# Score products issued in two pairs with a wait each, and eight instead of nine pieces of the final norm beside the expert tiles

### What does this kernel compute?

```python
# x: (4, 1024, 256) float32; 16 heads of 16 + 8 (rope) columns, 8 experts, 2 for each token
scores = clip(einsum('bhqd,bhkd->bhqk', Q, K), -80, 80)
weights = softmax(where(causal, scores, -inf) / sqrt(24))
x = layernorm(x + (weights @ V).reshape(B, S, 256) @ W_O)
p, e = top_k(softmax(x @ Wg), 2)
moe = sum over k of p[k] * (relu(x @ W1[e[k]] + b1[e[k]]) @ W2[e[k]] + b2[e[k]])
x = layernorm(x + moe)
```

### Which lines change?

The four score products of a step become two pairs. Each pair waits for its own place and signals by itself. Of the 16 final pieces 8 instead of 9 are worked on between the tiles, and 6 instead of 7 output pieces are sent ahead of the wait for the last stores.

```diff
-EARLY = 9
+EARLY = 8
 STATS_AT = {THIRD + 5 + i + (i > 3): i for i in range(EARLY)}
 RSTDS_AT = {at + 1: i for at, i in STATS_AT.items() if at + 1 < MOE_TILES}
...
-LAST_BEHIND = 7
+LAST_BEHIND = 6
...
-                    slots_free(SCORES_AT[b, u], 2)
                     for j in range(4):
+                        if j % 2 == 0:
+                            slots_free(SCORES_AT[b, u + j // 2], 1)
                         rows = slice(QUAD * j, QUAD * (j + 1))
                         mm = nc.tensor.matmul(scores[:, SCORES_AT[b, u + j // 2] % S_SLOTS, j % 2, o:CHUNK],
                                               heads[rows, g % 2, 1, kt * P:(kt + 1) * P],
                                               heads[rows, g % 2, 0, c * CHUNK + o:(c + 1) * CHUNK],
                                               start=True, stop=True)
-                    mm.then_inc(s_qk, 2)
+                        if j % 2 == 1:
+                            mm.then_inc(s_qk, 1)
```

### Where does the old version spend its time?

One profiled execution on the slowest core, in us unless ns is written; L12 is line 12 of the kernel. 1 busy time (PEld: TensorE's weight loads), 2 busy tenths in 40 slices (PEclk: granted clock), 3 DMA queues, 4 the chain that ended last, 5 costly groups with the idle time before them and its releaser, 6 DMA issues.

```text
span 807.7 us, 18837 instructions
## 1 busy us (share of the span) xinstructions
PE 750.1 (93%) x5787; PEld 432.6 (54%) x5787; DVE 503.8 (62%) x1502; ACT 465.9 (58%) x881; POOL 278.9 (35%) x444
## 2 busy tenths in 40 slices
PE   6898999999999999999999888999999999999970
PEld 3322333433333433333433223889999999999970
DVE  1575665687776677866777897547663333333675
ACT  2668658657767667677567577343344343433544
POOL 2132131131266131256231267123554222222454
PEclk9999999999999999999999999999999999999995
DMA  6001900000013000011100012866889877778846
GB/s 167 1 2 30 336 2 2 1 1 15 17 44 115 25 2 2 27 40 68 53 1 2 2 47 75 295 209 193 249 281 288 273 234 221 211 211 270 262 148 228
DMA packets 61761, 93.89 MB, mean 116 GB/s; under 512 B 10272, under 2 KB 32640, under 8 KB 61536
## 3 DMA queue, kind: packets, MB, share of 16 engines
q1 hardware_dynamic: 53792, 73.74, 30.4%
q0 software_dynamic: 6480, 17.83, 5.8%
q10 hardware_dynamic: 1392, 1.12, 0.5%
HBM read 69.45 MB, written 23.22 MB: 115 GB/s over the span
## 4 chain that ended last, share of the span: by engine, by line
PE 76%; DVE 8%; ACT 5%; issue 5%; POOL 2%; DMA 2%; SPq 1%; DVEq 0%; ACTq 0%; POOLq 0%
PE scores L733 16%; PE scores L819 14%; PE scores L831 14%; PE acc L753 12%; ACT p_sb L867 4%; PE scores L665 4%; PE misc L682 3%; DVE p_sb L1160 2%; PE misc L659 2%; PE scores L806 2%; PE misc L670 2%; PE misc L639 1%; POOL expert_in_scratch L1429 1%; PE misc L634 1%; DVE fst L1343 1%
## 5 line engine op out<-in xcount | busy, mean ns | idle before, releaser
L867 ACT ACTIVATE p_sb<-scores 128x1024 f32<-128x1024 f32 (+3 forms) x384 | 295.2, 816 | 139.8 <-PE scores L733 139.7
L1160 DVE TENSOR_SCALAR p_sb<-p_sb 128x1024 f32<-128x1024 f32 (+3 forms) x384 | 228.6, 609 | 99.3 <-ACT p_sb L867 95.9
L1410 POOL TENSOR_SCALAR_AFFINE_SELECT p_sb<-p_sb 128x256 f32<-128x256 f32 x256 | 111.4, 449 | 295.6 <-DVE p_sb L1160 295.4
L733 PE MATMUL scores<-heads 32*128 32x512 f32 (+3 forms) x1536 | 178.1, 532 | 22.2 <-ACT p_sb L867 19.1
L753 PE MATMUL acc<-p_sb,v_aug 128*17 128x512 f32 (+3 forms) x1536 | 161.0, 491 | 0.2 <-POOL p_sb L1410 0.2
L968 ACT ACTIVATE x_t<-scores,b_t 128x128 f32<-128x128 f32 x284 | 81.3, 368 | 103.3 <-PE scores L819 102.7
L831 PE MATMUL scores<-w_sb,x_t 128*128 x568 | 134.2, 379 | 0.0
L1456 POOL DMA_INDIRECT expert_out_scratch<-x_in,dest x71 | 70.1, 987 | 175.4 <-DVE dest L1321 107.5
L733 PEld LDWEIGHTS scores<-heads 32*128 32x128 f32 x1536 | 62.0, 183 | 102.1 <-ACT p_sb L867 66.6
L831 PEld LDWEIGHTS scores<-w_sb,x_t 128*128 128x128 f32 x568 | 102.5, 190 | 11.1
L1328 DVE TENSOR_TENSOR x_t<-scores,b_sb 128x256 f32<-128x256 f32 x71 | 30.2, 425 | 122.7 <-PE scores L831 115.6
(11 more groups left out here) (178 smaller groups left out, 709.0 us busy)
## 6 DMA issues: line engine op xcount, KB each, us to landing
w_sb<-in_L_ffn_W_dram SPq DMA_DIRECT2D x32, 512.0 KB, 4.9
heads<-in_L_ffn_W_dram SPq DMA_DIRECT2D x23, 512.0 KB, 4.9
v_aug<-in_L_ffn_W_dram SPq DMA_DIRECT2D x12, 512.0 KB, 4.1
z<-in_L_ffn_W_dram SPq DMA_DIRECT2D x12, 512.0 KB, 4.3
kr<-expert_in_scratch SPq DMA_DIRECT2D x36, 130.0 KB, 2.9
latent<-expert_in_scratch SPq DMA_DIRECT2D x35, 130.0 KB, 3.5
p_sb<-expert_out_scratch SPq DMA_DIRECT2D x16, 256.0 KB, 3.8
out_dram<-p_sb SPq DMA_DIRECT2D x16, 256.0 KB
```

What stands on the lines that cost most here:

```text
L733: mm = nc.tensor.matmul(scores[:, SCORES_AT[b, u + j // 2] % S_SLOTS, j % 2, o:CHUNK], heads[rows, g % 2, 1, kt * P:(kt + 1) * P], heads[r ...
L867: nc.scalar.activation(p_sb[:, u % P_SLOTS, :, o:CHUNK], scores[:, SCORES_AT[b, u] % S_SLOTS, :, o:CHUNK], ACT.Exp, scale=SCALE).then_inc( ...
L1160: nc.vector.tensor_scalar(pp, pp, EXP_LO, EXP_HI, ALU.max, ALU.min).then_inc(s_clip, 1)
L1410: nc.gpsimd.affine_select(out=pp, in_=pp, compare_op=ALU.is_ge, fill=0.0, base=0, pattern=[[0, 2], [1, P]], channel_multiplier=-1).then_in ...
```

### How long did it take before?

| | |
|---|---|
| time, median of 3 | 808.22 us (806.85 to 808.53) |
| the profiled execution: time, span | 809.46 us, 807.7 us |
| PE / DVE / ACT / POOL busy | 93% / 62% / 58% / 35% |

### What was predicted before the run?

During the attention TensorE was taken to set the time, losing mostly the wait for one of three score places. Sum: 808.2 - 11.5 (pairs) - 1.7 (end) = 795.0 us, range 788.5 to 802.5.

### Did it help?

Run time went down by 1.4%.

| | before | after |
|---|---|---|
| time, median of 4 | 808.38 us (806.85 to 809.98) | 797.19 us (796.89 to 799.14) |
| ratio, 95% interval | | 0.9863 (0.9839 to 0.9886) |
| the profiled execution: time, span | 809.46, 807.7 us | 799.14, 797.4 us |

The change made the kernel 11.2 us faster; 795.0 us was forecast. The profiled execution is the slowest of the four after the change; the other three took 796.89 to 797.21 us.

What follows compares the result with a forecast made beforehand.

Steps and rivals of the forecast that it cites:

- The prediction took the waits to stay as many: In each attention step: nothing is added, as many waits and products as before, one more signal.
- A bound on it: Ahead of the score products TensorE was idle for 22.2 us, of which 19.1 us ended with an exponential.
- The step that failed: In the score products: the first pair through some 0.3 us earlier, so the first exponential's place comes back as much earlier.
- The term that was too large: TensorE's wait ahead of the score products: the pairs save 60% of 19.1 us, 11.5 us.
- The reason named for the loss: In some attention steps ScalarE, at 816 ns an exponential and also copying, catches TensorE, so not all 19.1 us is saved.
- The other reason, VectorE: In the last slices of the attention VectorE is 90% busy and would hold the next products.
- The strongest way to the other side: Wait between pairs breaks up four overlapping products, 0.1 us in 192 steps: 19 us lost, about 814 us; slower 0.04.
- The end: Behind the attention: with eight pieces the root comes behind GpSimd's last store of expert rows, saving 1.5 to 2 us.

### Why was the prediction right, and which of its steps was not?

The forecast was 795.0 us, faster; measured were 797.19 us, 11.2 us less than before, where 13.2 were forecast.

**The main cause: TensorE waited for ScalarE to free a place of PSUM, and the pairs shortened that wait.** With the pairs alone the kernel took 799.64 us, 8.1 us less than before. Halving the columns of the exponential in the kernel before took 15.5 us away, and with that short exponential the pairs were worth only about 2.1 us. So what the pairs gain is this wait and nothing else of size. The wait is a loop, seen in the chain of the kernel before: first exponential, restart of TensorE, four products, and again the first exponential, 2.37 us in all.

```profile
35.58 1.03 ACT p_sb L867
36.62 0.14 issue
36.75 1.17 PE scores L733 x8
37.93 0.02 issue
```

In the changed kernel the first pair needs only an older place, and the first exponential needs only the first pair, so that the loop is open; the second pair still waits. Neither half of the edit opens it alone. With a wait for each pair but one signal behind all four products (802.59 us, 5.2 us gained) the loop is still closed and takes 2.25 us; followed step by step through both traces, no step in which TensorE had stood still gained more than 0.13 us. Of the 0.12 us less, 0.09 are a quicker restart: 0.05 us from the end of the exponential to the products instead of 0.14. Two waits stood ahead of the four products, and the trace has 191 separate wait instructions of 51 ns, against 31 with split waits. No run has four products behind a single wait, so the part of the restart is read from the traces and not isolated. The prediction took the waits to stay as many; it did not foresee that an instruction drops out. With a signal for each pair but the waits as before (806.21 us) the gain was 1.5 us, and with both 8.1, 1.4 more than their sum.

TensorE stood still for an exponential in 40 places, in steps in which it has little else to do: in the trace a step of the first batch with 512 columns and two projection products more took 2.90 us in all four kernels, while the three steps behind it, without another job, took 7.10 us before, 6.58 with the waits alone, 7.00 with the signals alone and 6.12 with both. That is why 192 steps yield 8 us.

**A bound on it was read rightly:** the idle time ahead of the score products that ended with an exponential, 19.1 us, is close to the 15.5 us that a shorter exponential takes away, while 3.6 us of it stayed.

**The step that failed: the first pair would be through some 0.3 us before the second.** It took 1.14 us for four products of 512 columns and 0.69 for one of their records to mean that they run one behind the other. They don't: each product has two passes (0.69 and 0.59 us), the four records of one pass start within 20 to 50 ns of each other, and two products by themselves also take 1.13 us. So the early signal alone let the exponential begin 0.03 us sooner, and the first pair, issued early, did not bring the end of the four forward. Issuing and signalling the first pair by itself pays because its exponential can start while the second pair is held back. The Trainium skill, TensorEngine Tiling (Array Packing), Tiling Modes, says that different tiles of the array can execute weight loads and products in parallel. The starts within 20 to 50 ns agree with that.

**The term that was too large: 60% of 19.1 us, 11.5 us, for the pairs.** They gave 8.1 us, 42%. The reason named for the loss, that ScalarE catches TensorE, is what the trace shows: with pairs ScalarE makes five exponentials in 4.89 us without a pause, 0.98 us each, so two of them, a step's share, take 1.96 us there. With exponentials of half the columns the changed kernel came to 788.3 us, 8.9 us less. The other reason, VectorE, wasn't isolated.

**Not foreseen: the idle time moves into the pair.** It fell by 20.6 us in the row, the busy time of the same products rose by 15.0 us. The strongest way to the other side, that the wait between the pairs breaks up the overlap at 0.1 us a step, didn't come: with both places free four products still span 1.14 us. Where the second pair is held back, they span up to 1.75 us, and that falls into time in which TensorE would have stood still.

**The end came as forecast:** 1.7 us were expected from one piece less between the tiles, and it gave 1.9 us (805.89 us with it alone). The last store of expert rows now follows TensorE's last product by 1.87 instead of 3.97 us. In the two profiled executions, whose spans differ by 10.3 us, the kernel gained 9.2 us until the last exponential and 2.4 behind the last product, and 1.2 us came back between: the first expert tiles begin sooner and wait for loads, 1.7 us in all against 0.4 before. TensorE's first tiles of the kernel after, with the idle time ahead of them:

```profile
499.91 0.44 PE L808 MATMUL scores<-ident,kr 128*128 128x128 f32 x2 [0.87 <-DMA kr<-expert_in_scratch]
...
503.60 1.58 PE L821 MATMUL scores<-x_t,w_sb 128*128 128x128 f32 x12 [0.81 <-DMA w_sb<-in_L_ffn_W_dram]
```

### What carries over to other kernels?

Where one engine fills several buffers in one go, wait for each buffer just ahead of the instructions that write it, and signal each as soon as it is full: here the waits alone gave 5.2 us, the signals alone 1.5, both 8.1. Look also for waits that stand as instructions of their own between a release and the restart; here the restart took 0.14 us behind two waits and 0.05 behind one. Before counting on an early signal, look whether the instructions really end one after the other; products in different row groups of TensorE end together, and signalling the first of them earlier brings next to nothing (0.03 us) until something draws them apart. And price such a change by the time of the stage, not by the idle column: here the idle time fell by 20.6 us and the attention by 9.0.

Making the exponential shorter was worth more (15.5 us with half its columns, which changes the output) than passing the wait around it (8.1 us). The Trainium skill, TensorEngine Tiling (Array Packing), Performance Considerations, warns that tiling speeds up TensorE but not the emptying of PSUM. The trace agrees: two exponentials of 0.98 us each, without a pause, stand against 1.14 us for the four products of a step.

### What did the runs show of the hardware?

TensorE's granted clock can fall inside a busy stage. In the profiled execution after the change TensorE stood still for 1.83 us (until 459.50, waiting for VectorE), and over the next 3.4 us its granted clock was 0.53, nearly all of it at 1.2 GHz; busy us of PE, PEld, DVE, ACT and POOL, granted clock, DMA share and GB/s:

```profile
457.60:459.50 1.90, 0.07 (x5) 0.01 (x1) 1.74 (x7) 1.14 (x2) 1.33 (x1) 0.94 0.01 3
459.50:462.90 3.40, 3.40 (x16) 1.38 (x20) 3.25 (x8) 0.23 (x1) 2.53 (x3) 0.53 0.40 141
462.90:466.30 3.40, 3.40 (x36) 1.00 (x32) 3.23 (x9) 3.14 (x4) 1.63 (x3) 1.00 0.15 53
```

That execution took 799.14 us at a mean clock of 0.987, the three others 796.89 to 797.21 at 0.989. The kernel with the pairs alone stood still for 1.82 us at the same place and kept its clock. What decides it between two such executions stays open, and so does what the 2 us come from: the attention took 469.9 us in this execution and in the one with the pairs alone, whose clock stayed. In the kernel with pairs and short exponentials the clock fell near the start, behind 4.7 us in which TensorE was busy for 3.11, for 13.6 us; the two executions at a mean clock of 0.977 took about 6 us more than the two at 0.986 and 0.987 (794.5 against 788.3).
